# Moving the running-sum carry and the weight-quantization job within a tile of an attention-plus-FFN kernel

## The edit

Three blocks of a first-stage tile change places. The carry block, formerly between the running sum and the products w, now stands behind the matmuls of L743. The evacuation of the next tile's k and v projections (evac_fkfv) and the quantization job (emit_bqjob), formerly at the tile's end, now stand in front of the carry block. The order of the last part of a tile becomes: products w, transposes, matmuls with A16, evac_fkfv, emit_bqjob, carry, addition to x2, its store, load of tile t + 2. No instruction is added or removed.

```diff
-        if c < NCH - 1:
-            for hh in range(2):
-                p.op("tensor", ... PSC[0:1, 0:512], onescol[:], z_s[r] ...)
...
-                p.op("scalar", ... copy(chi[...], PSC[0:1, 0:512]) ...)
-                p.op("vector", ... clo[...] = PSC - chi ...)
         fq_, wk_ = f"fqh_{r}", f"w_{r}"
         wtr = wt[r]
...
                     writes=[("psa2", hh * 512, (hh + 1) * 512)], accum=True)
+        if t + 1 < NT:
+            evac_fkfv(t + 1)
+        if t < len(wjobs):
+            emit_bqjob(t)
+        if c < NCH - 1:
+            for hh in range(2):
+                p.op("tensor", ... PSC[0:1, 0:512], onescol[:], z_s[r] ...)
...
+                p.op("scalar", ... copy(chi[...], PSC[0:1, 0:512]) ...)
+                p.op("vector", ... clo[...] = PSC - chi ...)
         p.op("vector", lambda v, r=r: v.tensor_tensor(
             x2_sb[r][:], x_sb[r][:], PSA[2][:], ALU.add),
             reads=[xk, "psa2"], writes=[f"x2_{r}"])
...
         if t + 2 < NT:
             tload(t + 2)
-        if t + 1 < NT:
-            evac_fkfv(t + 1)
-        if t < len(wjobs):
-            emit_bqjob(t)
```

More of the change, by code:

```diff
@@ L750, in build @@
                     writes=[("psa2", hh * 512, (hh + 1) * 512)], accum=True)
+        if t + 1 < NT:
[4 more added lines that the diff above has]
+            for hh in range(2):
+                p.op("tensor", lambda t_, hh=hh, r=r, c=c: t_.matmul(
+                    PSC[0:1, 0:512], onescol[:],
+                    z_s[r][:, hh * 512:(hh + 1) * 512],
+                    start=True, stop=(c == 0)),
+                    reads=["onescol", (zk, hh * 512, (hh + 1) * 512)],
+                    writes=["psc"], accum=True)
+                if c > 0:
+                    p.op("tensor", lambda t_, hh=hh, bs=bs: t_.matmul(
+                        PSC[0:1, 0:512], ones16[0:1, 0:1],
+                        chi[0:1, bs + hh * 512: bs + (hh + 1) * 512],
+                        start=False, stop=False),
+                        reads=["ones16", ("chi", bs + hh * 512, bs + (hh + 1) * 512)],
+                        writes=["psc"], accum=True)
+                    p.op("tensor", lambda t_, hh=hh, bs=bs: t_.matmul(
+                        PSC[0:1, 0:512], ones16[0:1, 0:1],
+                        clo[0:1, bs + hh * 512: bs + (hh + 1) * 512],
+                        start=False, stop=True),
+                        reads=["ones16", ("clo", bs + hh * 512, bs + (hh + 1) * 512)],
+                        writes=["psc"], accum=True)
+                p.op("scalar", lambda s, bs=bs, hh=hh: s.copy(
+                    chi[0:1, bs + hh * 512: bs + (hh + 1) * 512], PSC[0:1, 0:512]),
+                    reads=["psc"], writes=[("chi", bs + hh * 512, bs + (hh + 1) * 512)])
+                p.op("vector", lambda v, bs=bs, hh=hh: v.scalar_tensor_tensor(
+                    clo[0:1, bs + hh * 512: bs + (hh + 1) * 512],
+                    chi[0:1, bs + hh * 512: bs + (hh + 1) * 512], -1.0,
+                    PSC[0:1, 0:512], ALU.mult, ALU.add),
+                    reads=[("chi", bs + hh * 512, bs + (hh + 1) * 512), "psc"],
+                    writes=[("clo", bs + hh * 512, bs + (hh + 1) * 512)])
         p.op("vector", lambda v, r=r: v.tensor_tensor(
```

## The program it belongs to

```python
def attn(x, Wq, Wk, Wv):                 # x: layer-normed input
    q, k, v = x @ Wq.T, x @ Wk.T, x @ Wv.T
    fk = rfft(k); fk = fk / (abs(fk) + 1e-8)
    fq = rfft(q); fq = fq / (abs(fq) + 1e-8)
    fkv = cumsum(fk * rfft(v), axis=-2)  # running sum along the sequence
    return x + irfft(fkv * conj(fq))
x = x + attn(layernorm(x), Wq, Wk, Wv)   # x: 32 x 2048 x 1024 float32
x = x + ffn(layernorm(x))                # gate, up, down; inputs and weights
                                         # quantized to FP4 in blocks of 16
```

## The kernel as it stood

| | us |
|---|---|
| time, median of 2 runs (lowest, highest) | 8846.84 (8799.93, 8893.75) |
| profiled execution: its time | 8809.62 |
| profiled execution: span of the core that the profile shows (2); cores from, to | 8808.1; 8744.2, 8808.1 |
| busy in the span: DVE, PE, ACT | 5112.1, 4517.9, 2044.8 |
| share of the chain that ended last: DVE, PE, ACT, issue | 45%, 25%, 13%, 11% |
| kv projection on that chain, 32 matmuls from 2047.63 us | 9.63 |
| matmuls of L743 on that chain, 16 from 2017.11 us | 4.92 |
| the same 16 in another tile, from 3041.75 us (timeline) | 6.43 |

### Profiler output for the unedited kernel

The page is one execution under the profiler, slowest core; times in us unless marked ns, Lnnn a source line. Parts: engine busy times, 40 slices in busy tenths (PEclk is TensorE's granted clock), DMA queues, the critical chain, the costliest instruction groups (busy, mean ns, idle before and its releaser), DMA issues.

```text
span 8808.1 us, 63764 instructions; the slowest of 8 cores (8744.2 to 8808.1 us)
## 1 busy us (share of the span) xinstructions
PE 4517.9 (51%) x17096; PEld 1803.1 (20%) x17096; DVE 5112.1 (58%) x9316; ACT 2044.8 (23%) x2835; POOL 369.1 (4%) x464
## 2 busy tenths in 40 slices
PE   3444455444445554404555555555565555555655
PEld 1111111111111111102222222222222222222222
DVE  2444444444444444416666667766666666666676
ACT  0222222222222222202222222222222222222222
POOL 0000000000000000000000000000000000000000
PEclk8666666666666666657777777777667777766677
DMA  2111111111111111130000000000000000000000
GB/s 65 33 34 34 34 34 36 37 35 34 35 34 33 33 33 34 36 86 18 12 13 15 15 15 15 15 15 15 15 15 15 15 15 12 12 15 15 15 15 15
DMA packets 131791, 224.37 MB, mean 25 GB/s; under 512 B 76146, under 2 KB 77170, under 8 KB 131442
## 3 DMA queue, kind: packets, MB, share of 16 engines
q10 hardware_dynamic: 94578, 86.07, 3.4%
q1 hardware_dynamic: 18432, 67.12, 2.9%
q0 software_dynamic: 18432, 67.12, 1.9%
HBM read 118.56 MB, written 84.41 MB: 23 GB/s over the span
## 4 chain that ended last, share of the span: by engine, by line
DVE 45%; PE 25%; ACT 13%; issue 11%; DMA 3%; DVEq 1%; POOL 1%; ACTq 0%; POOLq 0%; SPq 0%
PE psa L525 7%; PE psa L920 4%; PE psa L928 4%; PE psa L743 4%; DVE lbh L361 2%; DVE bmh L956 2%; ACT lbh L364 2%; DVEq L157 1%; DVE lbh L391 1%; DVE lbh L382 1%; DVE lbh L400 1%; DVE lbh L397 1%; DVE lbh L373 1%; DVE hbP L947 1%; ACT up L944 1%
## 5 line engine op out<-in xcount | busy, mean ns | idle before, releaser
L994 PE MATMUL psa<-wdT,hqT 128*128 128x512 f16 x2816 | 940.3, 506 | 1133.7 <-ACT hqT L987 1118.5
L920 PE MATMUL psa<-wgT,xqT 128*128 128x512 f16 (+1 forms) x3072 | 1206.7, 400 | 409.8 <-ACT xqT L902 409.8
L928 PE MATMUL psa<-wuT,xqT 128*128 128x512 f16 (+1 forms) x3072 | 1198.6, 399 | 0.0
L507 PE MATMUL pst<-id,xln 128*128 128x128 f16 x512 | 134.8, 263 | 1152.1 <-DVE xln L496 1085.2
L994 PEld LDWEIGHTS psa<-wdT,hqT 128*128 128x128 f16 x2816 | 330.9, 122 | 1676.0 <-issue 1576.8
L982 PE MATMUL pst<-id,hqP 128*128 128x128 f16 x1408 | 336.5, 239 | 543.0 <-DVE hqP L412 361.7
L947 DVE TENSOR_TENSOR hbP<-sil,up 128x512 f16<-128x512 f16 (+1 forms) x384 | 142.4, 399 | 619.1 <-ACT up L944 619.1
L920 PEld LDWEIGHTS psa<-wgT,xqT 128*128 128x128 f16 x3072 | 325.2, 106 | 797.4 <-issue 586.3
L406 ACT ACTIVATE lbh<-hbP 128x1024 f16<-128x1024 f16 (+1 forms) x192 | 189.2, 985 | 1279.9 <-DVE lbh L400 1279.9
L525 PE MATMUL psa<-g_k,xlnT 128*128 128x512 f16 x1024 | 390.5, 471 | 116.3 <-ACT uu L587 109.2
L743 PE MATMUL psa<-a,wT 128*128 128x512 f16 x1024 | 369.4, 539 | 79.9 <-ACT wT L739 79.9
(11 more groups left out here) (159 smaller groups left out, 7899.0 us busy)
## 6 DMA issues: line engine op xcount, KB each, us to landing
x<-x SPq DMA_DIRECT2D x64, 512.0 KB, 4.9
x2spill<-x POOLq DMA_DIRECT2D x64, 512.0 KB, 5.7
x<-x2spill SPq DMA_DIRECT2D x64, 512.0 KB, 4.0
out<-x POOLq DMA_DIRECT2D x64, 512.0 KB, 3.0
qraw<-wg ACTq DMA_DIRECT2D x22, 512.0 KB, 3.9
qraw<-wu ACTq DMA_DIRECT2D x22, 512.0 KB, 3.9
qraw<-wd ACTq DMA_DIRECT2D x16, 512.0 KB, 4.0
wgq<-q16b ACTq DMA_DIRECT2D x22, 256.0 KB, 2.0
```

The lines of the kernel that those rows point to most:

```text
L507: p.op("tensor", lambda t_, j=j, r=r: t_.transpose(PST[:, j * 128:(j + 1) * 128], xln[r][:, j * 128:(j + 1) * 128], id16[:]), reads=[(xlk, ...
L920: t_.matmul(PSA[pj][:, 0:wj], xqT[rr][:, kk * 128:(kk + 1) * 128], WgT[:, kk * DFF + joff: kk * DFF + joff + wj], start=(kk == 0), stop=(k ...
L928: t_.matmul(PSA[pj][:, 512:512 + wj], xqT[rr][:, kk * 128:(kk + 1) * 128], WuT[:, kk * DFF + joff: kk * DFF + joff + wj], start=(kk == 0), ...
L994: t_.matmul(PSA[2][:, hh * 512:(hh + 1) * 512], hqT[r][:, gk * 128:(gk + 1) * 128], WdT[:, gk * D + hh * 512: gk * D + (hh + 1) * 512], st ...
```

## Measured

The edit cost 1.1% of the run time.

The changed kernel took 8934.03 us in the median (8859.04 to 8974.06), the kernel before 8840.54 us (8760.98 to 8906.33) in the same comparison: a ratio of 1.0107, 95% interval [1.0079, 1.0135]. It is slower by about 1.1%, and beyond the upper end of the forecast. The ratios, here and with the experiments, leave out the runs in which half of the chip's cores, or all of them, were slowed at a lower clock, so they need not be the quotients of the medians, which take in all runs.

The account below looks back on a forecast made before the run. The serial first-stage chain, 33.0 us from first carry matmul to next layer norm, was taken to set the time; some 2 us earlier per tile, 130 us in 60 tiles, gave 8,690 us, between 8,590 and 8,800.

Parts of the forecast that it names:

- the layer norm starts at about 2036.6: First-stage tile: the next tile's layer norm directly follows the x2 addition, at about 2036.6 instead of 2038.8, some 2 us earlier.
- the weights' load: Before the quantization job: issued 5.3 us after w begins, landing 3.9 us later; DVE waits for it, not the L743 matmuls.
- From w to the quantization job: First-stage tile: w starts at about 2006.0, its weights land at 2015.2, then the quantization job takes 15.5 us, to 2030.7.
- From w to the end of the x2 addition: First-stage tile, 2006.0 to 2036.6: after quantization ends at 2030.7 come 0.7 us, 4.0 us of carry and 1.2 us of addition.
- the carry: Exposed after the quantization job: 0.7 us until ACT has issued the store, then 4.0 us from first copy to last remainder.
- 130 us in 60 tiles: First stage: the total gain forecast from each next layer norm starting some 2 us earlier.
- The exposed q projection: On PE behind the second carry half: loses its cover, little harm expected; copy needed about 7 us after layer norm starts.
- a fall of TensorE's clock: Kv projection and L743 matmuls: 19.3 us instead of 14.6, losing 300 us in 64 tiles; slower by over 2% given 0.06.
- the hoped-for better clock behind the q projection: Kv projection: PE work right ahead of it could let it run at a better clock; no gain counted beyond the range.

## Looking back

### Why the prediction was wrong

**The main cause.** After the change DVE waits in 63 of 64 tiles, about 4.2 us each, until the x tile of the layer norm has landed: 266.2 us in all, against 3.9 us before. That is more than all that the change saved, 2.57 us per tile (below). With a third x buffer, which alone lets the load start a tile earlier, the changed kernel took 8623.37 us, 0.9819 [0.9742, 0.9897] of the kernel before, while the same buffer in the kernel before gave 1.0023 [0.9959, 1.0086]. With two buffers, but the x2 addition, its store and the load moved ahead of the carry, the changed kernel's wait fell to 37.8 us and its time to 8644.58 us, 0.9834 [0.9771, 0.9896].

**The step that failed.** The prediction let the next tile's layer norm start as soon as the x2 addition was done ("the layer norm starts at about 2036.6"). It priced the weights' load that the quantization job waits for and had no term for the other load of the tile. But the x2 addition is the last reader of the x buffer, the load of tile t + 2 overwrites it, and the next work on DVE is the layer norm of just that tile. Before the change, the 15.5 us of quantization lay between the addition and the layer norm and hid the load, so the trace of before shows no wait. It did show the slack: that load was issued at 2023.53 and its layer norm began at 2038.81, 15.3 us later, and the change takes the quantization out of just that gap and puts it in front of the load. The term left at zero measured 4.2 us per tile.

**What was right.** The other terms held. That DVE would wait for the weights' load and no longer for the matmuls with A16 is what came: it waited 365.3 us for weights, 18.3 us before, while its 568.1 us of waiting for those matmuls went. From w to the quantization job the prediction had 9.2 us (5.3 to the load's issue, 3.9 to its landing), and one tile of the trace after took 9.12 us (2016.29 - 2007.17). From w to the end of the x2 addition it had 30.6 us (2036.6 - 2006.0), and the same tile took 31.0 (2038.19 - 2007.17). The small excess lies in the carry: from the first copy to the start of the addition it took 4.5 us instead of 4.0, the three matmuls of its second half taking 1.53 us instead of 0.91, after some 13 us in which PE had sat idle. Over all tiles, a mean tile grew by 1.59 us (54.55 - 52.96); with 4.16 us of load wait added, (266.2 - 3.9) / 63, the rest of the tile got shorter by 2.57 us, where the prediction had about 2.2 (130 us in 60 tiles). The close match is partly luck: the 2.2 came from one tile, in which the matmuls with A16 held the chain for 4.9 us, against 5.7 us in a mean tile (10.7% of 52.96). The gain was there and was spent: with the third buffer the cores with a granted clock of at least 0.71 had a median span of 8605 us, against 8752 us in the kernel before, 147 us less where 130 were forecast. That the changed kernel's time stayed within 2% of before, to which the prediction gave 0.64, is luck: this gain and a larger loss partly cancelled.

**The exposed q projection.** The prediction expected little harm from its loss of cover. With the load wait removed by the third buffer, the kernel with that projection still exposed was 1.8% faster than before, so it did not decide the outcome. With the projection alone moved back under the quantization job, and the load wait left in, the kernel took 8838.08 us, 1.0035 [0.9986, 1.0084]. On cores with a granted clock of at least 0.71 that move brought the span from 8832 us only to 8828 us, with 8752 us before, so there its place did little harm. But in the changed kernel it ran beside the load wait (2035.47 to 2042.09 in one tile, in which the load landed at 2042.06); no run moves it with that wait gone, so what it costs then is not shown. Nor is it shown whether its place changes how often cores show a lower clock.

**The way to lose that was named.** The prediction's case for a slower kernel was a fall of TensorE's clock, for some 300 us. The granted clock of the first stage went from 0.65 to 0.64. On the chain, the kv projection took 17.5% of 3400 us before and 17.8% after; with mean tiles of 52.96 and 54.55 us that is 9.27 and 9.71 us per tile, so 28 us in 64 tiles. That is part of the loss, but a tenth of what was feared, and the hoped-for better clock behind the q projection did not come either. Cores with a granted clock of at least 0.71 lost 80 us too (8832 against 8752), so most of the loss is there on the cores with the highest clocks too.

**The length of the wait.** The x load moves 512 KB and took a median of 4.0 us from issue to landing after the change and 4.9 us before. The Trainium skill, "SBUF — State Buffer", section "The DMA setup-cost knee", fits a transfer as about 2 us plus its bytes at 436 GB/s; for 512 KB that makes an estimate of 3.2 us. The traces lie 0.8 us above it after the change and 1.7 us before. The Trainium skill, "Trainium Kernel Development and Optimization", section "Best Practices", advises to double-buffer so that transfers run under computation. The x tiles were double-buffered in both kernels, and the trace shows that this alone did not suffice: with two buffers the wait was 3.9 us in one order and 266.2 us in the other.

### What to carry to other kernels

When an instruction moves, ask which buffer it is the last to read, what refills that buffer, and what stands next in line for the refill. A load that is never waited for in the old trace may be hidden by exactly the work that the change moves in front of its trigger. A wait that comes from reuse can be taken away in two ways, one more buffer or an earlier last reader; trying both is a cheap test of the cause.

### What the runs showed of the hardware that was not expected

The same 16 matmuls of the q projection took 6.6 us in a tile of the changed kernel and 3.9 us in one of the kernel before. The rows are those of busy time by stretch, for the q projection and then the kv projection, of the changed kernel and then of the kernel before; stretch, its length, busy us and number of instructions of PE, PEld, DVE, ACT and POOL, granted clock of TensorE as a share of full speed, DMA share, GB/s.

```profile
2035.50:2042.00 6.50, 6.50 (x17) 2.12 (x16) 1.81 (x2) 1.62 (x3) 0.65 (x1) 0.53 0.40 125
2051.00:2061.00 10.00, 10.00 (x33) 3.82 (x33) 3.65 (x9) 3.01 (x5) 0.00 (x0) 0.69 0.00 0
```

```profile
2021.90:2025.70 3.80, 3.80 (x17) 1.47 (x15) 3.20 (x5) 0.00 (x0) 0.65 (x1) 0.92 0.14 9
2047.60:2057.20 9.60, 9.59 (x33) 3.72 (x33) 3.65 (x9) 3.08 (x6) 0.00 (x0) 0.72 0.00 1
```

In the changed kernel the granted clock stood at 0.53 during the q projection, close to the lower of its two levels (1.2 of 2.4 GHz). PE had sat idle for 13.62 us before the second carry half and went from its three matmuls straight to the q projection; start us, us, engine, line, operation, with the idle time in brackets:

```profile
2034.02 0.58 PE L727 MATMUL psc<-z,onescol 128*1 128x512 f16 x1 [13.62 <-DVE clo L749]
2035.47 6.62 PE L539 MATMUL psa<-g_q,xlnT 128*128 128x512 f16 x16
```

In the kernel before the granted clock stood at 0.92, with the matmuls of the A16 product just done. What was not expected is the second row of each pair. Having the q projection run only 9 us ahead of the kv projection (which starts at 2050.97, against the q projection's end at 2042.09) did not raise the kv projection's clock: 0.69, against 0.72 in the kernel before, where 16.9 us without matmuls lay ahead of the transposes that precede it. Over all tiles of these two cores the median matmul of the q projection went from 379 to 631 ns, and that of the kv projection from 435 to 437 ns. With the q projection back under the quantization job, one kv projection had a granted clock of 0.79 and took 8.90 us, but on a core whose clock over the whole run was higher (0.716, against 0.698), so this is not shown to come from the order.
